# A new order of TensorE's work within a step, an earlier softmax, and the slope read from memory

## The chip, the core and the metric

The kernel runs on one core of one Trainium2 chip. The metric is device time in microseconds (us), the median of several executions. PE is TensorE, DVE is VectorE, ACT is ScalarE, POOL is GpSimd, SP is SyncE, which here only issues DMAs. PEld is TensorE's weight load.

## What is computed

Attention pooling of a recommender: for each of 2048 queries, a small network scores 200 keys of 128 values, a masked softmax turns the scores into weights, and the weights sum the keys. Everything is fp32. H is 64, L 200, D 128.

```python
qe = jnp.broadcast_to(q[:, None, :], k.shape)
feat = jnp.concatenate([qe, k, qe - k, qe * k], axis=-1)
h = feat @ W1 + b1
h = jnp.where(h >= 0, h, alpha[0] * h)
a = (h @ W2 + b2)[..., 0]
a = jnp.where(mask == 0, jnp.float32(NEG), a)
w = jax.nn.softmax(a, axis=-1)
return jnp.einsum('bl,bld->bd', w, k)
```

## The kernel before

**Tiles and groups.** A tile is 16 queries with their 200 keys each (128 partitions by 25 slices of 128); there are 128 tiles. Four tiles make a group, which shares one softmax. All engines run the same loop of steps `n` (136 of them): in step n TensorE works on the first layer of tile n, on the second layer (the scores) of tile n - 1, and on the pooling of tile m = n - 6 (`LAG`).

**First layer.** Four `pairs` per tile, p = 4n to 4n + 3, each 32 matmul instructions (16 fp32 matmuls) into one of three double banks of `hP`. The weights `weff` hold each query's own matrix; GpSimd makes them a tile ahead, in two operations (L414, L418), in two buffers. `first_layer(p)` (L200) runs the second half of pair p - 1 and the first half of pair p, so pair p is complete after `first_layer(p + 1)`. It waits until the pair p - 3 has been taken out of its bank (`act_done`), and for the first pair of a tile also for the transposed keys and for `weff_done`.

**Leaky rectifier.** ScalarE's `scale_pair(p)` (L462) writes slope * h + bias into `act`, two activations a pair, with the slope held in a register (L480) and the bias as one value per partition. VectorE's `activate(p)` (L531) takes the larger of that and `hP`, and counts `act_done`. VectorE also transposes the keys of coming tiles in four pieces, 768, 768, 768 and 896 wide (L529), one between each two maxima. All engines take their work strictly in the order written.

**Second layer.** `second_layer(n, k)` (L217), four fp32 matmuls, needs the pairs up to 4n + 2k + 1 and sums scores of four tiles into `scoreP`. `act` has one buffer per half k, which ScalarE may fill again after `score_done`.

**Softmax.** In the step with n mod 4 = 0 the scores of a group are complete. VectorE masks them into `logits` and takes the negated maximum (`mask_scores`, L540), ScalarE takes exp with its sum (L510) and refills `logits` for the next group (`fill`, L476). The probabilities go to DRAM and back in another layout: SyncE's `write_probs` and `read_probs`. GpSimd spreads them into `pool_w` (L453), in its queue between the weights of coming tiles.

**Pooling.** `pool_keys(m, j0, j1)` (L232): 25 slices, split as 12 (the head) and 13. In the late step (n mod 4 = 2, n > 6) `add_parts` (L245) stands in the head's place, and all 25 slices at the end. ScalarE copies the sums out (`parts`, L489, and `pooled`, L501).

**Loads.** SyncE waits for TensorE's count of instruction blocks (`block_begun`, every 256 TensorE instructions) and in each block issues the key loads for slots that have come free, and whatever of writing, reading, masks and output falls into that block (`write_at` and the like, in steps).

Of the kernel before, what the change touches and what calls it, by code (L numbers as in the profile page):

```python
# [7 lines left out]
I32 = mybir.dt.int32  # L8
ALU = mybir.AluOpType
ACT = mybir.ActivationFunctionType  # L10
# [7 lines left out]
TILES = B // SUB  # L18
GT = 4
# [27 lines left out]
def ge(eng, sem, value):  # L47
    if value > 0:
        eng.wait_ge(sem, value)


def attention_pooling(nc, r_q, r_k, r_mask, W1, b1, alpha, W2, b2, out):
# [9 lines left out]
    with ExitStack() as ctx:  # L62
# [96 lines left out]
        def _(pe):  # L159
# [57 lines left out]
            def second_layer(n, k):  # L217
                wait(act_done, PAIRS * n + 2 * k + 2)
                if n == 0 and k == 0:
                    wait(fold, 11)  # L220
                if n % GT == 0 and k == 0:
                    wait(scores_read, n // GT)
                t = HALVES * (n % GT) + k
                for a in range(QUADS):
                    mm = matmul(scoreP[QP * a:QP * a + HALF_Q, 0:L],
                                   w2win[:, HALF_Q - 2 - 2 * t:2 * HALF_Q - 2 - 2 * t],
                                   act[:, k, a, :], start=(t == 0), stop=(t == HALVES * GT - 1))
                    if a == 0 and in_new_block():
                        mm.then_inc(block_begun, 1)
                mm.then_inc(score_done, 1)  # L230
# [44 lines left out]
            for n in range(STEPS):  # L275
                step = (n, sent)
                m = n - LAG
                late = n > LAG and m % GT == 0
                if n <= TILES:
                    first_layer(PAIRS * n)  # L280
                if 0 <= n - 1 < TILES:
                    second_layer(n - 1, 0)
                if n < TILES:
                    first_layer(PAIRS * n + 1)
                if late and m <= TILES:
                    add_parts(m // GT - 1)
                if 0 <= m < TILES and not late:
                    pool_keys(m, 0, HEAD_J)
                if n < TILES:
                    first_layer(PAIRS * n + 2)  # L290
                if 0 <= n - 1 < TILES:
                    second_layer(n - 1, 1)
                if n < TILES:
                    first_layer(PAIRS * n + 3)
                if 0 <= m < TILES:

                    pool_keys(m, 0 if late else HEAD_J, J)

        @block.sync
        def _(sp):  # L300
# [37 lines left out]
            def first_at(place):  # L338

                return sum(at < place for at in begun)  # L340
# [16 lines left out]
                    sp.dma_start(out_rows[g, c], pooled[QP * c:QP * c + HALF_Q, g % 2, :]  # L357
                                 ).then_inc(out_done[g % 2], 16)


            write_at = [first_at(GT * (g + 1) + 1.05) - 1 for g in range(GROUPS)]
            mask_at = [first_at(GT * (g + 1) + 2.0) for g in range(GROUPS)]
            out_at = [first_at(GT * (g + 1) + LAG + 0.7) for g in range(GROUPS)]
            last = len(begun)
# [2 lines left out]
            for b, at in enumerate(begun):  # L367

                sp.wait_ge(block_begun, b + 1)
                for y in range(LOADS):  # L370
                    n, x = part // LOADS, part % LOADS
                    m = n - SLOTS
                    many = (math.floor(at) + AHEAD + 1) * LOADS - part > LOADS
                    early = x == 0 and m % GT > 0
                    free_at = m + LAG + 0.45 if early else m + LAG + 0.96
                    if n >= TILES or at < free_at or (y == LOADS - 1 and not many):
                        break
                    if early:

                        sp.wait_ge(head_done, m + 1 - m // GT)  # L380
                    else:
                        sp.wait_ge(part_done, m + 1)
                    load_part(n, x)
                    part += 1
                for g in range(GROUPS):
                    if write_at[g] + 1 == b:
                        read_probs(g)
                    if mask_at[g] == b and g + 2 < GROUPS:
                        sp.wait_ge(scores_read, g + 1)
                        load_mask(g + 2)  # L390
                    if out_at[g] == b:
                        write_out(g)
                    if write_at[g] == b and GT * (g + 1) < TILES:
                        write_probs(g)
            assert part == TILES * LOADS
            for g in range(GROUPS - 1):
                if out_at[g] == last and GT * (g + 1) + LAG < TILES:
                    write_out(g)
            write_probs(GROUPS - 1)
            read_probs(GROUPS - 1)  # L400
            for g in range(GROUPS):
                if out_at[g] == last and GT * (g + 1) + LAG >= TILES:
                    write_out(g)
            for x in range(2):
                sp.wait_ge(out_done[x], 16 * QUADS * (GROUPS // 2))
# [52 lines left out]
        @block.scalar  # L458
        def _(act_e):
            a_ = nc.scalar  # L460

            def scale_pair(p):  # L462

                if not 0 <= p < PAIRS * TILES:
                    return
                n, k, pair = p // PAIRS, p // 2 % 2, p % 2
                act_e.wait_ge(main_done, p + 1)
                if pair == 0:
                    ge(act_e, score_done, HALVES * (n - 1) + k + 1)
                for a in (2 * pair, 2 * pair + 1):  # L470
                    a_.activation(act[:, k, a, :], hP[:, 2 * (p % HSETS) + a % 2, 0:L], ACT.Identity,  # L471
                                  bias=biast[:, n, k, a:a + 1], scale=slope).then_inc(t_done, 1)

            def fill(g):

                a_.activation(logits[:], neg[:], ACT.Identity, bias=nshift[:, g:g + 1]).then_inc(logits_ready, 1)  # L476

            act_e.wait_ge(params_in, 6 * 16)
            slope = act_e.alloc_register("slope")
            a_.reg_load(slope, al[0:1, 0:1].bitcast(I32))  # L480
            a_.preload_act_table(ACT.Exp)
            act_e.wait_ge(bias_done, QUADS + 1)

            for n in range(STEPS):
                m = n - 1 - LAG
                if 0 <= m < TILES:
                    act_e.wait_ge(part_done, m + 1)
                    ge(act_e, pooled_done, m // GT)
                    a_.activation(parts[:, m % GT, :], poolP[:, 0:D], ACT.Copy).then_inc(parts_done, 1)  # L489
                scale_pair(PAIRS * n - 1)  # L490
                scale_pair(PAIRS * n)
                if n == 0:
                    act_e.wait_ge(fold, 11)
                    fill(0)
                if m % GT == GT - 1 and 0 <= m < TILES:

                    g = m // GT
                    act_e.wait_ge(pooled_done, g + 1)
                    act_e.wait_ge(inv_done, g + 1)
                    ge(act_e, out_done[g % 2], g // 2 * 16 * QUADS)  # L500
                    a_.activation(pooled[:, g % 2, :], poolP[:, D:2 * D], ACT.Copy,  # L501
                                  scale=inv_sum[:, g % 2:g % 2 + 1]).then_inc(pooled_moved, 1)
                scale_pair(PAIRS * n + 1)
                scale_pair(PAIRS * n + 2)
                g = n // GT - 1
                if n % GT == 0 and 0 <= g < GROUPS:
                    act_e.wait_ge(max_done, g + 1)
                    ge(act_e, probs_out, (g - 1) * 16)
                    ge(act_e, inv_done, g - 1)
                    a_.activation(expd[:, g % 2, :], logits[:], ACT.Exp, bias=neg_max[:],  # L510
                                  accum_out=exp_sum[:, g % 2:g % 2 + 1]).then_inc(exp_done, 1)
                    if g + 1 < GROUPS:
                        act_e.wait_ge(exp_done, g + 1)
                        fill(g + 1)

        @block.vector
        def _(dve):
# [75 lines left out]

            for n in range(STEPS):
                g = n // GT - 1
                transpose_piece(n + 1, 2)
                activate(PAIRS * n - 1)
                transpose_piece(n + 1, 3)
                activate(PAIRS * n)
                if n % GT == 1 and 0 <= g < GROUPS:  # L600
                    dve.wait_ge(exp_done, g + 1)
                    ge(dve, pooled_moved, g - 1)
                    v_.reciprocal(inv_sum[:, g % 2:g % 2 + 1], exp_sum[:, g % 2:g % 2 + 1]).then_inc(inv_done, 1)
                transpose_piece(n + 2, 0)
                activate(PAIRS * n + 1)
                if n % GT == 0 and 0 <= g < GROUPS:
                    mask_scores(g)
                transpose_piece(n + 2, 1)
                activate(PAIRS * n + 2)

# [19 lines left out]
```

## Time and profile before

| what | value |
|---|---|
| median of 3 runs | 919.58 us (919.26 to 923.77) |
| profiled execution | 919.26 us |
| its span, first to last instruction | 917.4 us |
| TensorE matmul busy | 847.1 us, 92% |
| VectorE busy | 763.8 us, 83% |
| ScalarE busy | 456.9 us, 50% |
| GpSimd busy | 656.3 us, 72% |
| DMA engines, key queue | 74.2% of the span |

Busy time is a mean over the whole span and matmuls overlap, so a busy TensorE may still be waiting between runs of matmuls. Lines of the profile name a group as line, engine, operation, output<-inputs. All matmuls have line L174, a helper, so they are told apart by the tile they write: `hP` first layer, `scoreP` second layer, `poolP` pooling. "x32" counts instructions; a bracket holds the idle time before and what ended it.

### The profile page before, as it was taken

Reading aid. Unit: us, or ns where it says so; the run is one execution under the profiler, and the core shown is the slowest. Engines: PE = TensorE matmul, PEld = TensorE weight load, DVE = VectorE, ACT = ScalarE, POOL = GpSimd, SP = SyncE. Lnnn points to the kernel's source line nnn. Section 1 sums busy time; section 2 is a strip of 40 time slices with the busy share of each in tenths; the row PEclk is TensorE's granted clock in tenths of the full one; section 3 lists DMA queues with packets and bytes.
Section 4 is the critical chain, followed back from the end, with each engine's and each line's share of the span. In section 5 each row is a group of like instructions: output and inputs, shape, how many; then the busy total and the mean of one; then the engine's idle time right before and its main releaser. Section 6 shows DMA issues by size and latency. Waiting matters only on the chain.

```text
span 917.4 us, 55564 instructions
## 1 busy us (share of the span) xinstructions
PE 847.1 (92%) x25216; PEld 542.6 (59%) x25216; DVE 763.8 (83%) x1143; ACT 456.9 (50%) x1281; POOL 656.3 (72%) x401
## 2 busy tenths in 40 slices
PE   1889999989999999999999999999999999999995
PEld 0546666655666666566666666655666566566664
DVE  4899888988889888788898888888888889888860
ACT  0355555545555555445555554555555455555551
POOL 2677877757877776877777777767787777787851
PEclk9799999999999999999999999999999999999999
DMA  8866788877788887778888876878888678888810
GB/s 240 327 236 204 254 256 267 268 238 241 230 257 261 263 269 251 229 223 257 259 265 269 255 250 213 276 246 264 256 265 276 214 245 261 259 264 271 256 53 12
DMA packets 85451, 222.47 MB, mean 243 GB/s; under 512 B 27360, under 2 KB 35552, under 8 KB 85216
## 3 DMA queue, kind: packets, MB, share of 16 engines
q1 hardware_dynamic: 85216, 218.93, 74.2%
q8 instruction: 198, 3.24, 1.4%
q14 instruction: 37, 0.30, 0.1%
HBM read 214.57 MB, written 4.33 MB: 239 GB/s over the span
## 4 chain that ended last, share of the span: by engine, by line
PE 86%; DVE 5%; issue 5%; ACT 1%; POOL 1%; DMA 1%; SPq 1%; POOLq 0%; ACTq 0%
PE hP L174 48%; PE poolP L174 26%; PE scoreP L174 12%; DVE keysT L529 3%; DVE act L537 2%; ACT act L471 1%; DMA keys<-in_r_q 1%; POOL weff L418 1%; POOL weff L414 0%; DVE keysT L583 0%; SPq L320 0%; SPq L317 0%; SPq L318 0%; POOL pool_w L453 0%; DVE biast L586 0%
## 5 line engine op out<-in xcount | busy, mean ns | idle before, releaser
L471 ACT ACTIVATE act<-hP,biast 128x200 f32<-128x200 f32 x1024 | 382.1, 424 | 377.9 <-PE hP L174 377.8
L174 PE MATMUL hP<-keysT,weff 32*64 32x200 f32 x16384 | 496.0, 343 | 31.5 <-issue 14.7
L529 DVE STREAM_TRANSPOSE keysT<-keys 128x768 f32<-128x768 f32 (+1 forms) x512 | 509.1, 995 | 0.0
L174 PEld LDWEIGHTS hP<-keysT,weff 32*64 32x64 f32 x16384 | 302.1, 132 | 181.9 <-issue 135.8
L537 DVE TENSOR_TENSOR act<-hP,act 128x400 f32<-128x400 f32 x512 | 283.1, 553 | 120.3 <-ACT act L471 117.7
L414 POOL TENSOR_TENSOR weff<-qX,wp 128x1024 f32<-128x1024 f32 x128 | 243.7, 1904 | 129.0 <-PE hP L174 113.1
L418 POOL TENSOR_TENSOR weff<-weff,wk 128x1024 f32<-128x1024 f32 x128 | 303.5, 2371 | 10.0
L174 PE MATMUL poolP<-keys,pool_w 128*16 128x128 f32 x6400 | 239.1, 275 | 11.3 <-issue 9.8
L174 PEld LDWEIGHTS poolP<-keys,pool_w 128*16 128x16 f32 x6400 | 172.5, 96 | 78.3 <-issue 74.9
L453 POOL TENSOR_TENSOR pool_w<-probs_k,own_b 128x400 f32<-128x400 f32 x128 | 111.1, 869 | 111.3 <-DMA probs_k<-probs_scratch 97.4
L174 PE MATMUL scoreP<-act,w2win 128*16 128x200 f32 x2048 | 138.1, 339 | 2.3 <-issue 1.8
L174 PEld LDWEIGHTS scoreP<-act,w2win 128*16 128x16 f32 x2048 | 33.8, 94 | 78.0 <-DVE act L537 40.5
L489 ACT ACTIVATE parts<-poolP 128x128 f32<-128x128 f32 x128 | 34.9, 273 | 55.3 <-PE poolP L174 55.3
L174 PE MATMUL poolP<-parts,place 128*128 128x128 f32 x256 | 37.0, 288 | 0.9 <-ACT parts L489 0.9
L174 PEld LDWEIGHTS poolP<-parts,place 128*128 128x128 f32 x256 | 31.0, 191 | 10.2 <-issue 10.2
L174 PE MATMUL hP<-qX,wq 32*64 32x256 f32 x64 | 4.0, 642 | 17.2 <-DVE wq L570 17.2
L501 ACT ACTIVATE pooled<-poolP,inv_sum 128x128 f32<-128x128 f32 x32 | 11.8, 368 | 13.2 <-PE poolP L174 13.2
L510 ACT ACTIVATE expd<-logits,neg_max 128x200 f32<-128x200 f32 x32 | 14.8, 461 | 2.5 <-DVE neg_max L550 2.4
L476 ACT ACTIVATE logits<-neg,nshift 128x200 f32<-128x200 f32 x32 | 14.8, 462 | 1.0
L174 PEld LDWEIGHTS hP<-qX,wq 32*64 32x64 f32 x64 | 1.8, 200 | 18.4 <-DVE wq L570 17.2
L544 DVE COPY_PREDICATED logits<-masks,scoreP 128x200 f32<-128x200 int32 x32 | 12.1, 377 | 0.7 <-PE scoreP L174 0.7
L550 DVE TENSOR_REDUCE neg_max<-logits 128x1 f32<-128x200 f32 x32 | 11.6, 361 | 1.1
(35 smaller groups left out, 29.5 us busy)
## 6 DMA issues: line engine op xcount, KB each, us to landing
keys<-in_r_k SPq DMA_DIRECT2D x256, 576.0 KB, 5.2
keys<-in_r_k SPq DMA_DIRECT2D x128, 448.0 KB, 5.1
probs_scratch<-expd SPq DMA_DIRECT2D x32, 100.0 KB, 4.2
masks<-in_r_mask SPq DMA_DIRECT2D x128, 12.5 KB
probs_k<-probs_scratch SPq DMA_DIRECT2D x128, 12.5 KB
out_rows<-pooled SPq DMA_DIRECT2D x128, 8.0 KB
keys<-in_r_q SPq DMA_DIRECT2D x4, 256.0 KB, 5.0
act<-in_L_rec_W SPq DMA_DIRECT2D x4, 128.0 KB, 6.3
```

The source lines that it names most:

```text
L174: return t_.matmul(*args, **flags)
L414: g_.tensor_tensor(weff[:, n % 2, :, :, :], qX[:, n, :, :].unsqueeze(3).broadcast_to([P, BQ, CD, H]), wp[:].unsqueeze(1).broadcast_to([P, ...
L418: g_.tensor_tensor(weff[:, n % 2, :, :, :], weff[:, n % 2, :, :, :], wk[:].unsqueeze(1).broadcast_to([P, BQ, CD, H]), ALU.add).then_inc(we ...
L453: g_.tensor_tensor(pool_w[:, m % 2, :, :], probs_k[:, g % 2, t, :].unsqueeze(2).broadcast_to([P, J, SUB]), own_b[:].unsqueeze(1).broadcast ...
L471: a_.activation(act[:, k, a, :], hP[:, 2 * (p % HSETS) + a % 2, 0:L], ACT.Identity, bias=biast[:, n, k, a:a + 1], scale=slope).then_inc(t_ ...
L476: a_.activation(logits[:], neg[:], ACT.Identity, bias=nshift[:, g:g + 1]).then_inc(logits_ready, 1)
L489: a_.activation(parts[:, m % GT, :], poolP[:, 0:D], ACT.Copy).then_inc(parts_done, 1)
L501: a_.activation(pooled[:, g % 2, :], poolP[:, D:2 * D], ACT.Copy, scale=inv_sum[:, g % 2:g % 2 + 1]).then_inc(pooled_moved, 1)
L510: a_.activation(expd[:, g % 2, :], logits[:], ACT.Exp, bias=neg_max[:], accum_out=exp_sum[:, g % 2:g % 2 + 1]).then_inc(exp_done, 1)
L529: v_.transpose(keysT[:, n % TBUF, j0 * D:j1 * D], keys[:, n % SLOTS, j0 * D:j1 * D]).then_inc(keysT_done, 1)
L537: v_.tensor_tensor(act[:, k, 2 * pair:2 * pair + 2, :], hP[:, bank:bank + 2, 0:L], act[:, k, 2 * pair:2 * pair + 2, :], ALU.max).then_inc( ...
L544: v_.copy_predicated(logits[:].rearrange("p (i j) -> p i j", i=KP), masks[:, g % 2, :].rearrange("p (i j) -> p i j", i=KP), scoreP[:, 0:L] ...
```

## The change

1. **TensorE's order in a step.** Before: `first_layer(4n)`, `second_layer(n - 1, 0)`, `first_layer(4n + 1)`, the pooling's head (or `add_parts`), `first_layer(4n + 2)`, `second_layer(n - 1, 1)`, `first_layer(4n + 3)`, the rest of the pooling. After: `first_layer(4n)`, `first_layer(4n + 1)`, the pooling's head (or `add_parts`), `second_layer(n - 1, 1)`, `first_layer(4n + 2)`, `first_layer(4n + 3)`, the rest of the pooling, `second_layer(n, 0)`. The k = 0 half of tile n is thus scored at the end of its own step.
2. **VectorE.** `mask_scores` goes from behind `activate(4n + 1)` to behind `activate(4n)`, and the reciprocal of the sum from the next step to behind `activate(4n + 1)` of this one.
3. **ScalarE.** exp and `fill` go from behind `scale_pair(4n + 2)` to behind `scale_pair(4n)`. The slope is read from `al[:]`, a column with one value for each partition, and no longer from a register.
4. **SyncE.** `write_probs` goes ahead of the key loads of its block, at the first block from 0.5 of the step on; `read_probs` follows behind the loads of the same block rather than of the next.

```diff
-                if n <= TILES:
+                if n < TILES:
                     first_layer(PAIRS * n)
-                if 0 <= n - 1 < TILES:
-                    second_layer(n - 1, 0)
-                if n < TILES:
                     first_layer(PAIRS * n + 1)
+                if n == TILES:
+                    first_layer(PAIRS * n)
...
-                if n < TILES:
-                    first_layer(PAIRS * n + 2)
                 if 0 <= n - 1 < TILES:
                     second_layer(n - 1, 1)
                 if n < TILES:
+                    first_layer(PAIRS * n + 2)
                     first_layer(PAIRS * n + 3)
...
+                if n < TILES:
+                    second_layer(n, 0)
...
-            write_at = [first_at(GT * (g + 1) + 1.05) - 1 for g in range(GROUPS)]
+            write_at = [first_at(GT * (g + 1) + 0.5) for g in range(GROUPS)]
...
                 sp.wait_ge(block_begun, b + 1)
+                for g in range(GROUPS):
+                    if write_at[g] == b:
+                        write_probs(g)
...
-                    if write_at[g] + 1 == b:
+                    if write_at[g] == b:
                         read_probs(g)
...
-                    if write_at[g] == b and GT * (g + 1) < TILES:
-                        write_probs(g)
...
-                                  bias=biast[:, n, k, a:a + 1], scale=slope).then_inc(t_done, 1)
+                                  bias=biast[:, n, k, a:a + 1], scale=al[:]).then_inc(t_done, 1)
...
-            act_e.wait_ge(params_in, 6 * 16)
-            slope = act_e.alloc_register("slope")
-            a_.reg_load(slope, al[0:1, 0:1].bitcast(I32))
```

TensorE's queue, one step, the first layer as `hP`, the second as `scoreP`, the pooling as `poolP` (16 fp32 matmuls are 32 instructions). Before, from F0:

```order
L174 MATMUL hP<-keysT,weff 64x200 x16
L174 MATMUL scoreP<-act,w2win 16x200 x4
L174 MATMUL hP<-keysT,weff 64x200 x16
L174 MATMUL poolP<-keys,pool_w 16x128 x12
L174 MATMUL hP<-keysT,weff 64x200 x16
L174 MATMUL scoreP<-act,w2win 16x200 x4
L174 MATMUL hP<-keysT,weff 64x200 x16
L174 MATMUL poolP<-keys,pool_w 16x128 x13
```

After, the same step; x32 is two first-layer calls:

```order
L174 MATMUL hP<-keysT,weff 64x200 x32
L174 MATMUL poolP<-keys,pool_w 16x128 x12
L174 MATMUL scoreP<-act,w2win 16x200 x4
L174 MATMUL hP<-keysT,weff 64x200 x32
L174 MATMUL poolP<-keys,pool_w 16x128 x13
```

Eight runs of one shape became six; the sixth, `scoreP` of `second_layer(n, 0)`, stands behind these five.

ScalarE's queue around the softmax. `parts` is the first work of a step, so eight `act` activations belong to one step. Before:

```order
L489 ACTIVATE parts<-poolP 128x128
L471 ACTIVATE act<-hP,biast 128x200 x8
L510 ACTIVATE expd,exp_sum<-logits,neg_max 128x200
L476 ACTIVATE logits<-neg,nshift 128x200
L489 ACTIVATE parts<-poolP 128x128
```

After:

```order
L485 ACTIVATE parts<-poolP 128x128
L470 ACTIVATE act<-hP,biast,al 128x200 x4
L496 ACTIVATE expd,exp_sum<-logits,neg_max 128x200
L475 ACTIVATE logits<-neg,nshift 128x200
L470 ACTIVATE act<-hP,biast,al 128x200 x4
L485 ACTIVATE parts<-poolP 128x128
```

exp and the refill now stand ahead of the activations of two pairs, 4n + 1 and 4n + 2.

## Rows read from the trace of the kernel before

**Rows 1.** the granted clock of the core: span, mean clock
```profile
core 0: 917.4 us, clock 0.992
```

**Rows 2.** the chain that ended last, shares of the span by line
```profile
by line: PE hP L174 48.4%; PE poolP L174 25.9%; PE scoreP L174 12.1%; issue 4.6%; DVE keysT L529 2.8%; DVE act L537 1.6%; ACT act L471 1.2%; DMA keys<-in_r_q 0.7%; POOL weff L418 0.5%; POOL weff L414 0.4%; DVE keysT L583 0.2%; SPq L320 0.2%
```

**Rows 3.** timeline, TensorE, one step: start us, us, engine line op out<-in xcount
```profile
460.56 0.93 PE L174 MATMUL hP<-keysT,weff 32*64 32x200 f32 x32
...
461.42 0.54 PE L174 MATMUL scoreP<-act,w2win 128*16 128x200 f32 x8
...
461.88 0.93 PE L174 MATMUL hP<-keysT,weff 32*64 32x200 f32 x32
...
462.75 0.85 PE L174 MATMUL poolP<-keys,pool_w 128*16 128x128 f32 x24
...
463.53 0.99 PE L174 MATMUL hP<-keysT,weff 32*64 32x200 f32 x32
...
465.77 1.05 PE L174 MATMUL poolP<-keys,pool_w 128*16 128x128 f32 x26
...
466.75 0.93 PE L174 MATMUL hP<-keysT,weff 32*64 32x200 f32 x32
```

**Rows 4.** the chain in order of time: start us, us, what
```profile
118.94 1.09 PE poolP L174 x8
149.37 1.63 PE poolP L174 x50
```

**Rows 5.** timeline of step 128, all engines
```profile
894.03 0.91 PE L174 MATMUL hP<-keysT,weff 32*64 32x200 f32 x16
...
894.87 0.54 PE L174 MATMUL scoreP<-act,w2win 128*16 128x200 f32 x8
895.01 0.74 ACT L471 ACTIVATE act<-hP,biast 128x200 f32<-128x200 f32 x2 [0.59 <-PE hP L174]
...
895.22 0.84 PE L174 MATMUL poolP<-keys,pool_w 128*16 128x128 f32 x24
895.78 0.57 DVE L537 TENSOR_TENSOR act<-hP,act 128x400 f32<-128x400 f32 x1 [1.26 <-ACT act L471]
896.41 0.13 PEld L174 LDWEIGHTS scoreP<-act,w2win 128*16 128x16 f32 x8 [0.63 <-DVE act L537]
```

**Rows 6.** timeline, the start of step 8
```profile
76.64 0.59 PE L174 MATMUL hP<-keysT,weff 32*64 32x200 f32 x16
```

**Rows 7.** timeline, TensorE and GpSimd, a late step and the next
```profile
365.98 0.87 POOL L453 TENSOR_TENSOR pool_w<-probs_k,own_b 128x400 f32<-128x400 f32 x1 [5.16 <-DMA probs_k<-probs_scratch]
...
367.61 1.70 PE L174 MATMUL poolP<-keys,pool_w 128*16 128x128 f32 x50
...
368.79 2.34 POOL L418 TENSOR_TENSOR weff<-weff,wk 128x1024 f32<-128x1024 f32 x1
...
371.24 0.94 PE L174 MATMUL hP<-keysT,weff 32*64 32x200 f32 x32 [1.92 <-issue]
```

**Rows 8.** timeline, VectorE, two maxima with the wide transpose between
```profile
462.31 0.58 DVE L537 TENSOR_TENSOR act<-hP,act 128x400 f32<-128x400 f32 x1 [0.36 <-ACT act L471]
...
463.82 0.54 DVE L537 TENSOR_TENSOR act<-hP,act 128x400 f32<-128x400 f32 x1
```

**Rows 9.** instructions by tile, ScalarE: duration ns min/median/max
```profile
L489 ACT ACTIVATE parts<-poolP x128: 254/277/278, 70.6 to 911.2; 128x128 f32<-128x128 f32 x128
...
L501 ACT ACTIVATE pooled<-poolP,inv_sum x32: 367/368/370, 93.5 to 912.8; 128x128 f32<-128x128 f32 x32
```

**Rows 10.** timeline, VectorE and ScalarE at the end of the step of rows 3
```profile
465.80 0.38 DVE L544 COPY_PREDICATED logits<-masks,scoreP 128x200 f32<-128x200 int32 x1
...
466.61 0.46 ACT L510 ACTIVATE expd<-logits,neg_max 128x200 f32<-128x200 f32 x1
...
467.56 0.26 ACT L489 ACTIVATE parts<-poolP 128x128 f32<-128x128 f32 x1
```

**Rows 11.** the page, costliest groups: VectorE's transposes, busy and mean ns, idle before
```profile
L529 DVE STREAM_TRANSPOSE keysT<-keys 128x768 f32<-128x768 f32 (+1 forms) x512 | 509.1, 995 | 0.0
```

More of the change, by code:

```diff
@@ L392, in _ @@
                         write_out(g)
-                    if write_at[g] == b and GT * (g + 1) < TILES:
-                        write_probs(g)
             assert part == TILES * LOADS
[L396 to L400, printed above, removed]
-            for g in range(GROUPS):
-                if out_at[g] == last and GT * (g + 1) + LAG >= TILES:
+            for g in range(GROUPS):
+                if write_at[g] == last:
+                    write_probs(g)
+                    read_probs(g)
+            for g in range(GROUPS):
+                if out_at[g] == last:
                     write_out(g)
@@ L494, in _ @@
                     fill(0)
[L495 to L504, printed above, removed]
                 g = n // GT - 1
@@ L514, in _ @@
                         fill(g + 1)
+                if m % GT == GT - 1 and 0 <= m < TILES:
+                    g = m // GT
+                    act_e.wait_ge(pooled_done, g + 1)
+                    act_e.wait_ge(inv_done, g + 1)
+                    ge(act_e, out_done[g % 2], g // 2 * 16 * QUADS)
+                    a_.activation(pooled[:, g % 2, :], poolP[:, D:2 * D], ACT.Copy,
+                                  scale=inv_sum[:, g % 2:g % 2 + 1]).then_inc(pooled_moved, 1)
+                scale_pair(PAIRS * n + 1)
+                scale_pair(PAIRS * n + 2)
         @block.vector
@@ L595, in _ @@
                 g = n // GT - 1
+                group = n % GT == 0 and 0 <= g < GROUPS
                 transpose_piece(n + 1, 2)
@@ L599, in _ @@
                 activate(PAIRS * n)
-                if n % GT == 1 and 0 <= g < GROUPS:
+                if group:
+                    mask_scores(g)
+                transpose_piece(n + 2, 0)
+                activate(PAIRS * n + 1)
+                if group:
                     dve.wait_ge(exp_done, g + 1)
@@ L603, in _ @@
                     v_.reciprocal(inv_sum[:, g % 2:g % 2 + 1], exp_sum[:, g % 2:g % 2 + 1]).then_inc(inv_done, 1)
[L604 to L607, printed above, removed]
                 transpose_piece(n + 2, 1)
```

## The prediction

> **What bounds the kernel now.** I read the span and clock first: 917.4 us at a granted clock of 0.992 [rows 1], so the clock takes nothing worth arguing about. The profiled execution took 919.26 us, 1.86 us more than its span and 0.3 us below the median; the sum is made against 919.26. Then the chain of work that ended last: the reader should see that 86% of it is TensorE (48.4 + 25.9 + 12.1) and 4.6% issue [rows 2]. TensorE sets the time, and VectorE and ScalarE count only where TensorE waits for them. Then the timeline of a step. Call the four `first_layer` calls of step n F0 to F3, the two `second_layer` calls S0 and S1, the two pieces of pooling Ph (12 slices) and Pt (13).
>
> From start to start, in rows 3: F 0.86, S 0.46, Ph 0.78, Pt 0.98 us. Four F, two S and one of each pooling piece make 4 x 0.86 + 2 x 0.46 + 0.78 + 0.98 = 6.13 us. The late step (n mod 4 = 2) has `add_parts` (1.09) for Ph and all 25 slices (1.63) for Pt [rows 4]: 7.10. An undisturbed group of four steps is 3 x 6.13 + 7.10 = 25.49 us. Measured, the 120 steps from the start of step 8 to that of step 128 take 894.03 - 76.64 = 817.4 us [rows 5, 6], 27.25 per group, so 1.76 us per group (52.7 in all) are stalls. Walking the 30 late steps in the timeline, from the start of the 50 pooling matmuls to the next F: 17.5 us of it lies there. One of the 30 [rows 7]: the pooling starts at 367.61 and is over 1.63 later, yet F starts at 371.24. GpSimd explains it: its in-order queue sat 5.16 us in `pool_w` for the probabilities, until 365.98, and so the second half of `weff` ends at 368.79 + 2.34 = 371.13, which F0 needs. The other 35.2 us are scattered pauses, many inside one run of matmuls, where the chain says issue [rows 2].
>
> **TensorE's new order.** F0 F1 Ph S1 F2 F3 Pt S0: the same matmuls. Two things could change in their own time. S followed by pooling, which has the same tile shape (128 rows, 16 columns), takes 0.35 (894.87 to 895.22) rather than 0.46 [rows 5], so pooling followed by S may also save 0.11, twice a step. And F after F may be shorter than 0.86, since no change of shape stands between; no undisturbed row shows one. Bounds: nothing to some 0.5 us per step. I count the 0.11 and leave F at 0.86, because, as the next part shows, TensorE then waits anyway.
>
> **The loop through ScalarE and VectorE.** A pair of activations starts 0.98 after the start of the F that finishes its matmuls, VectorE's maximum starts 0.77 later, TensorE may use it 0.63 after that (starts at 894.03, 895.01, 895.78, 896.41) [rows 5]. With the 896-wide transpose between, one maximum starts 1.51 after the other [rows 8].
>
> **The slope as an operand.** `scale` was a register and becomes `al[:]`, a column of one value per partition, in all 1024 activations of L471. The nearest rows: `parts` (128x128, constant scale) 277 ns, `pooled` (same shape, same source, per-partition scale) 368 ns [rows 9]: 91 ns for such an operand. L471 has one already, its bias. So the second costs between 0 (both fetched at once) and 91 ns each, 0 to 0.18 us per pair. I take 0.18, since those two are the only pair of the trace that differs by just this.
> The Trainium skill (ScalarE: Activation LUTs, What ACT_TABLE_LOAD costs) states that each per-partition pointer operand adds about 93 ns; the trace agrees for the first (91 ns), and no run here shows the second. By that rule the result is the forecast; by a free second operand it is the first rival.
>
> **A normal step after the change**, from the start of F0 at 0. Activations of pair 4n-1 at 0.98, maximum at 0.98 + 0.77 + 0.18 = 1.93, TensorE may use it at 2.56. F0, F1 and Ph are over at 1.72 + 0.67 = 2.39, so S1, which now stands right behind Ph, waits 0.17. F2 at 3.02. The maximum of pair 4n starts at 1.93 + 1.51 = 3.44, usable at 4.07; F2 is over at 3.88, so F3 waits until 4.07, over at 4.93. Pt 0.87, S0 at 5.80 (its pair 4n+1 is ready: activations at 4.00, usable at 5.58), next F0 at 6.26. Before, this loop had room: F3 came at 0.86 + 0.46 + 0.86 + 0.78 + 0.86 + 0.46 = 4.28, the maximum was usable at 3.89. So the normal step goes from 6.13 to **6.26**.
>
> **The step with the softmax** (n mod 4 = 0). Mask and maximum move ahead on VectorE, behind the maximum of pair 4n: from 3.44 + 0.46 = 3.90 (the scores are there: S1 from 2.56 takes 0.46, which leaves 0.9). exp starts 0.81 after the mask [rows 10]: 4.71. It stands on ScalarE ahead of pair 4n+1 now, with the refill of `logits` behind it, and the next ScalarE work starts 0.95 after exp [rows 10]: 5.66 instead of 4.00. Maximum at 5.66 + 0.77 + 0.18 = 6.61, usable at 7.24, for which S0 at the end of the step waits from 5.80. Next F0 at 7.24 + 0.46 = **7.70**. Before, mask came 5.24 and exp 6.05 after the step's start [rows 3, 10], behind pair 4n+2, and nothing waited: 6.13. In this step the change puts 1.4 us of softmax work in the way of the one pair that the next S needs. The reciprocal, moved into this step, is behind that maximum and delays nothing TensorE waits for.
>
> **The late step.** F0, F1, then 1.09: S1 at 2.81, F2 at 3.27, F3 at 4.13, pooling at 4.99, 1.63 - 0.11 = 1.52, S0 at 6.51, end **6.97** instead of 7.10.
>
> **SyncE's queue.** The write of the probabilities goes ahead of the key loads of its block, and the read follows in the same block rather than one block later; a block is 256 instructions of some 388 in a step, 4.0 us. The exp is 1.3 us earlier as well. 5.3 us earlier against an average stall of 0.6 and the 2.0 us of the one shown [rows 7]: the 17.5 us should go. Queued behind the new waits of SyncE (for exp, then for the write) are the key loads of the block, up to some 2 us late. Cover: VectorE's transposes never wait for keys in this trace (0.0 us idle before 512 of them) [rows 11], and a slot is refilled 1.5 steps (9 us) ahead of its first transpose. Priced at nothing; if delayed loads run into instruction fetches, perhaps a pause of 1 us per group.
>
> **The sum.** Group: 7.70 + 2 x 6.26 + 6.97 = 27.19 against 25.49, +1.70, times 30 = +51.0. The wait for `weff` is gone: -17.5. Of the 35.2 us of scattered pauses I let a third (11.7) fall into waits that are there anyway: 1.4 us in one step of four, 0.17 and 0.19 in the others. Start: one more softmax step before step 8, +1.4. End: one pair on the way to the last softmax, +0.2. Together +23.4 on 919.26: **942.7 us**. F after F run faster would not shorten the normal step, which waits at both places; no hidden pauses at all would add 12.
>
> **Rivals.**
> 1. The second operand is free. Then 0.18 goes twice from the softmax step and once from two others, 0.72 per group, 21.6 in all: 921. With F after F faster too (F0 to F2 by some 0.13 each), the late step loses up to 0.24 more, 7 in all: 914. The new order would pay, and the kernel be the same or **faster**: from 943, or 936 with that gain, down to 919 takes 0.14 to 0.20 us per pair less, so it decides at a second operand of almost nothing, under 0.04 us per pair. For it: the register value had to come from somewhere too. Against: the 91 ns [rows 9]. Chance 0.12.
> 2. The probabilities still come late, or the delayed key loads meet instruction fetches: the stall stays (+17.5) or pauses of 1 us per group come (+30): 955 to 975. For it: SyncE now waits twice within a block. Against: 5.3 us of new lead. Chance 0.13.
> 3. ScalarE's delay is cushioned more than I see (exp and refill overlap, or a price between the bounds, 0.09 per pair): 924 to 932. Chance 0.13.
> 4. The forecast's own neighbourhood, 932 to 955: 0.62.
>
> **How the numbers follow.** The likeliest case gives 943. From 926 to 960 lie case 4, most of case 3 and a part of case 2: 0.8. About 0.5%, 4.6 us, is what a measurement here can tell from no change. Slower by more: cases 2 and 4 and most of 3, 0.86. Within 0.5%: half of case 1 and the edge of case 3, 0.07. Faster: the other half, 0.07.
>
> **What would show it.** Duration of the activations near 516 ns and pairs of 0.93; F0 to F0 of 6.2 to 6.3 in normal steps, 7.7 after the softmax, under 7.0 in late ones; S0 waiting some 1.4 us for VectorE's maximum once per group; no wait for `weff` behind the 50 pooling matmuls; GpSimd's wait for the probabilities near zero. Activations of 425 ns would make it wrong, and so would softmax steps below 7 us.

## The result, and the profile after

| | median | range of runs |
|---|---|---|
| before | 921.67 us | 919.26 to 924.95, 4 runs |
| after | 945.74 us | 941.32 to 948.64, 4 runs |

The ratio is 1.0259 (95% interval 1.0212 to 1.0305): slower, 943 forecast. The profiled execution of after has a span of 944.5 us against 917.4, 27.1 more, at the same granted clock of 0.992. In what follows a ratio is taken from undisturbed executions alone and a median from all, so the two can differ by up to 1%.

The chain that ended last, after:

```profile
by line: PE hP L174 29.4%; PE poolP L174 16.0%; issue 15.2%; DVE act L533 12.3%; PE scoreP L174 8.8%; ACT act L470 8.5%; DVE keysT L525 3.2%; ACT expd L496 1.9%; DVE neg_max L546 1.2%; DVE logits L540 1.1%; DMA keys<-in_r_q 0.6%; DVE keysT 
```

TensorE had 86% of it before [rows 2] and has 54% now; VectorE's maxima (L533), ScalarE's activations (L470) and the softmax have come in. A kernel bound by TensorE became one bound by a loop through three engines.

A step with the softmax in the timeline, TensorE, ScalarE and VectorE (start us, us, engine line op out<-in xcount, idle before):

```profile
471.79 1.65 PE L174 MATMUL hP<-keysT,weff 32*64 32x200 f32 x64
...
472.76 1.75 ACT L470 ACTIVATE act<-hP,biast,al 128x200 f32<-128x200 f32 x4 [0.93 <-PE hP L174]
...
473.37 0.85 PE L174 MATMUL poolP<-keys,pool_w 128*16 128x128 f32 x24
473.72 0.57 DVE L533 TENSOR_TENSOR act<-hP,act 128x400 f32<-128x400 f32 x1 [0.39 <-ACT act L470]
...
474.35 0.54 PE L174 MATMUL scoreP<-act,w2win 128*16 128x200 f32 x8
...
475.24 0.54 DVE L533 TENSOR_TENSOR act<-hP,act 128x400 f32<-128x400 f32 x1
475.70 0.37 DVE L540 COPY_PREDICATED logits<-masks,scoreP 128x200 f32<-128x200 int32 x1
...
476.50 0.46 ACT L496 ACTIVATE expd<-logits,neg_max 128x200 f32<-128x200 f32 x1 [1.99 <-DVE neg_max L546]
...
476.69 1.05 PE L174 MATMUL poolP<-keys,pool_w 128*16 128x128 f32 x26
...
477.45 1.73 ACT L470 ACTIVATE act<-hP,biast,al 128x200 f32<-128x200 f32 x4
478.39 0.57 DVE L533 TENSOR_TENSOR act<-hP,act 128x400 f32<-128x400 f32 x1 [0.88 <-ACT act L470]
...
479.02 0.53 PE L174 MATMUL scoreP<-act,w2win 128*16 128x200 f32 x8 [1.28 <-DVE act L533]
...
479.49 0.57 PEld L174 LDWEIGHTS hP<-keysT,weff 32*64 32x64 f32 x32 [0.33 <-issue]
```

Read it from 471.79 as zero: mask at 3.91, exp at 4.71, ScalarE's next pair at 5.66, its maximum at 6.60, S0 at 7.23, next F0 at 7.70. The forecast had 3.90, 4.71, 5.66, 6.61, 7.24 and 7.70. The row of S0 names its releaser: 1.28 us idle until VectorE's maximum.

The waits, after (engine line, releaser: us in total, times, longest):

```profile
PEld scoreP L174 <- DVE act L533: 80.8, 127, 2.6
...
PE scoreP L174 <- DVE act L533: 43.6, 60, 2.3
...
POOL pool_w L452 <- DMA probs_k<-probs_scratch: 22.8, 10, 8.0
```

Matmuls of the second layer waited 43.6 us for VectorE's maximum; before it was 0.4. GpSimd waits 22.8 us for the probabilities in all; before, one such wait alone was 5.16 [rows 7]. And the activations, duration in ns as min/median/max:

```profile
L470 ACT ACTIVATE act<-hP,biast,al x1024: 497/517/527, 29.2 to 920.8; 128x200 f32<-128x200 f32 x171
```

**Where the 27.1 us lie.** "Undisturbed" below is the length of a step that recurs to within 0.01 us in most or the shortest of its 30 instances; what a group of four steps takes beyond that I call pauses.

| us per group | undisturbed steps (softmax, next, late, last) | sum | measured | pauses |
|---|---|---|---|---|
| before | 6.13, 6.13, 7.10, 6.13 | 25.49 | 27.25 | 1.76 |
| after | 7.70, 6.22, 6.88, 6.22 | 27.02 | 28.02 | 1.00 |

Thirty groups: +45.9 of undisturbed length, -22.8 of pauses. The start up to step 8 is 2.1 us longer (78.7 against 76.6), the end after the start of step 128 1.7 longer (25.1 against 23.4).

### The profile page after: what moved, and what is told of

The parts are those of the page before. It is cut to its first block, busy times and chain, and to the rows that moved or that the text cites. A ratio compares the mean times of both kernels' runs of the same rounds, so it can differ in the third digit from the quotient of the medians.

```text
span 944.5 us, 55534 instructions
## 1 busy us (share of the span) xinstructions
PE 832.5 (88%) x25216; PEld 557.3 (59%) x25216; DVE 768.4 (81%) x1143; ACT 533.8 (57%) x1281; POOL 656.0 (69%) x401
## 4 chain that ended last, share of the span: by engine, by line
PE 54%; DVE 18%; issue 15%; ACT 11%; DMA 1%; SPq 0%; POOL 0%; DVEq 0%; ACTq 0%; POOLq 0%
PE hP L174 29%; PE poolP L174 16%; DVE act L533 12%; PE scoreP L174 9%; ACT act L470 8%; DVE keysT L525 3%; ACT expd L496 2%; DVE neg_max L546 1%; DVE logits L540 1%; DMA keys<-in_r_q 1%; DVE keysT L579 0%; SPq L320 0%; SPq L317 0%; SPq L318 0%; POOL pool_w L452 0%
## 5 line engine op out<-in xcount | busy, mean ns | idle before, releaser
L470 ACT ACTIVATE act<-hP,biast,al 128x200 f32<-128x200 f32 x1024 | 459.5, 515 | 293.2 <-PE hP L174 287.6
L174 PE MATMUL hP<-keysT,weff 32*64 32x200 f32 x16384 | 468.3, 340 | 23.9 <-issue 15.2
L174 PEld LDWEIGHTS hP<-keysT,weff 32*64 32x64 f32 x16384 | 308.5, 131 | 178.9 <-issue 103.1
L533 DVE TENSOR_TENSOR act<-hP,act 128x400 f32<-128x400 f32 x512 | 284.4, 556 | 141.1 <-ACT act L470 135.2
L174 PE MATMUL poolP<-keys,pool_w 128*16 128x128 f32 x6400 | 241.5, 275 | 13.5 <-issue 12.0
L174 PE MATMUL scoreP<-act,w2win 128*16 128x200 f32 x2048 | 154.4, 338 | 49.5 <-DVE act L533 43.6
L452 POOL TENSOR_TENSOR pool_w<-probs_k,own_b 128x400 f32<-128x400 f32 x128 | 111.3, 870 | 34.7 <-DMA probs_k<-probs_scratch 22.8
L174 PEld LDWEIGHTS scoreP<-act,w2win 128*16 128x16 f32 x2048 | 49.4, 95 | 87.6 <-DVE act L533 80.8
```

The lines of the kernel that those rows point to most:

```text
L174: return t_.matmul(*args, **flags)
L452: g_.tensor_tensor(pool_w[:, m % 2, :, :], probs_k[:, g % 2, t, :].unsqueeze(2).broadcast_to([P, J, SUB]), own_b[:].unsqueeze(1).broadcast ...
L533: v_.tensor_tensor(act[:, k, 2 * pair:2 * pair + 2, :], hP[:, bank:bank + 2, 0:L], act[:, k, 2 * pair:2 * pair + 2, :], ALU.max).then_inc( ...
```

## The experiments

Twelve kernels besides; five of them (n1 to n4, h3) leave out key bytes, so they compute with stale keys and serve to measure only. First two parts of the change undone, alone and together, and one part made alone. All four ran on one chip, where before took 921.1 us.

**a1, the register back in the changed kernel.**

```diff
-                                  bias=biast[:, n, k, a:a + 1], scale=al[:]).then_inc(t_done, 1)
+                                  bias=biast[:, n, k, a:a + 1], scale=slope).then_inc(t_done, 1)
```

> The changed kernel with the slope back in a register; all orders as changed. Theory (the column costs 0.09 us an activation, on a loop that TensorE waits for): activations back to 425 ns; softmax step 7.70 - 2 x 0.18 = 7.34, normal step 6.22 - 0.18 = 6.04, late step 6.88 to about 6.72; 0.87 us per group of four steps, 26 us, plus 1 at the start: 919 us, range 914 to 925. Rival (ScalarE is busy 57% of the time, so longer activations hide and the order alone did the harm): 940 to 946.

Measured 939.9 us, ratio to before 1.0127 (1.0055 to 1.0198). The total is the rival's, the steps are the theory's. Its undisturbed steps are 7.33, 6.04, 6.69, 6.04, which is the forecast to 0.03 us, and the activations are back at 423 ns; but pauses rose from 1.00 to 1.75 us per group. The column's price is real and most of it did not come back: by the ratios 12 us of the 27 that the steps gave.

**a2, exp, refill and reciprocal back in their places.**

```diff
                 scale_pair(PAIRS * n + 1)
                 scale_pair(PAIRS * n + 2)
+                g = n // GT - 1
+                if n % GT == 0 and 0 <= g < GROUPS:
+                    act_e.wait_ge(max_done, g + 1)
...
```

> The changed kernel with exp and the refill of the logits back behind pair 4n+2 on ScalarE, and the reciprocal back in the next step; mask and maximum stay early, slope in the column, TensorE's and SyncE's order as changed. Theory (exp and refill hold up pair 4n+1, for which S0 waits 1.35 us): that wait shrinks to some 0.3, since mask and maximum (0.69 us on VectorE) still stand ahead of the maximum of pair 4n+1: softmax step 7.70 to about 6.5, 31 times 1.2 = 37, less 5 for pauses that no longer fall into the wait: 914 us, range 905 to 920. Rival (the loop through VectorE gives the time and exp's place is hidden behind it): above 935.

Measured 934.7 us, 1.0112 (1.0064 to 1.0160). Again the step is as forecast (softmax step 6.53, expected 6.5) and the kernel is not: pauses 1.83.

**a3, both.**

> Both of the above. Theory: the two add up. Normal 6.04, softmax about 6.4, late 6.72: 25.2 per group against 27.0 of the changed kernel, 55 us, less 7 for pauses that come out of hiding: 898 us, range 888 to 906, which is below both kernels. Rival (one bound behind both, so that taking away one uncovers the other): no lower than 912.

Measured 927.6 us, 1.0063 (1.0015 to 1.0110). Undisturbed 6.35, 6.04, 6.69, 6.04, sum 25.13, less than before has; pauses 2.55. The profiled execution, 934.9 us, was one of the longer ones. The steps became 1.89 us per group shorter than in the changed kernel, 57 us, and by the ratios (1.0063 against 1.0259) 18 us of them came through; the forecast was 898 us.

**b1, the column alone in the kernel before.**

```diff
-                                  bias=biast[:, n, k, a:a + 1], scale=slope).then_inc(t_done, 1)
+                                  bias=biast[:, n, k, a:a + 1], scale=al[:]).then_inc(t_done, 1)
```

> The kernel before with one change, the slope as a column. Theory (in the old order F3 comes 4.28 us after the step's start and its maximum is usable at 3.89, so 0.18 us fits in): activations 515 ns, all steps' undisturbed lengths as before (6.13, 7.10), total 919 to 926. Rival (a price per activation that shows wherever it stands): 0.18 us in each of the four pairs of a step is 92 us, in one of them 23: 942 or more.

Measured 921.4 us, 0.9989 (0.9946 to 1.0032). The activations take 513 ns and the steps stay at 6.13 and 7.10. The longer activations cost nothing in an order that leaves F3 0.39 us of room (4.28 against 3.89); in one that leaves none, 0.18 us per pair show in full as a step's length.

So the theory of the steps stood, and a new question took its place: what are the pauses, and why do they grow when the steps shrink? A row of each kind from a3, TensorE and SyncE's queue:

```profile
866.65 3.68 SPq L303 DMA_DIRECT2D keys<-in_r_k  x4
...
867.27 1.61 PE L174 MATMUL hP<-keysT,weff 32*64 32x200 f32 x58
...
870.76 0.56 PE L174 MATMUL hP<-keysT,weff 32*64 32x200 f32 x6 [1.89 <-issue]
```

Sixty-four matmuls of one kind stop after 58, a place where the profile shows nothing that they wait for, while four key loads are being issued. And the windows around it (us, busy by engine, granted clock, DMA share, GB/s):

```profile
867.00:871.00 4.00, 2.11 (x69) 1.41 (x64) 3.63 (x7) 1.73 (x5) 2.53 (x2) 1.00 0.88 277
871.00:875.00 4.00, 4.00 (x54) 2.69 (x56) 0.95 (x2) 0.37 (x1) 3.37 (x3) 0.59 0.95 335
```

The DMA engines are busy 0.88 and 0.95 of these windows, against 0.71 over the whole run, and after this pause the granted clock falls to 0.59 for a stretch. That is the exception: of 25 stops of over 0.9 us between steps 8 and 128 of a3, three are followed by such a drop within 2 us. The next four kernels ask whether the loads do it, or SyncE's new order, or TensorE's own. Before took 925.3 us on their chip.

**n1 and n2, before and after without most of the key bytes.**

```diff
-                    load_part(n, x)
+                    c0 = LOAD_CUT[x] * D
+                    sp.dma_start(keys[:, n % SLOTS, c0:c0 + 8],
+                                 k_tiles[n][:, c0:c0 + 8]).then_inc(keys_in[n % LANES][x], 16)
```

> The kernel before, with the key loads after the first ten tiles cut to 8 of their 1152 or 896 columns; every wait and instruction stays, the keys computed on are stale. Theory (the scattered pauses are instruction fetches that queue behind key loads, and the probabilities are late because they queue there too): all 52.7 us above the undisturbed steps go, steps of 6.13 and 7.10 throughout, 866 us, range 862 to 872. Rival (pauses belong to TensorE's own order or to fixed fetch times): above 890.

> The changed kernel with the same cut. Theory: its undisturbed steps throughout, 7.70, 6.22, 6.88, 6.22, so 945.7 less 30.3 of pauses: 914 us, range 910 to 920, and 48 above the other kernel without key loads. This is what the new orders and the column cost once loads disturb neither. Rival (half of the loss is from SyncE's later key loads): the two kernels less than 30 us apart.

Measured 868.8 us (868.1 to 870.9) and 916.6 us (915.5 to 920.0). Pauses 0.01 us per group in both; 29 of the 30 late steps of n1 are 7.10, without a wait for `weff`. The difference is 47.8 us: that is the price of the change by itself, and 24 of it were won back in the real kernels by what loads do to both.

**c1, a3 with SyncE's old order.**

```diff
-            write_at = [first_at(GT * (g + 1) + 0.5) for g in range(GROUPS)]
+            write_at = [first_at(GT * (g + 1) + 1.05) - 1 for g in range(GROUPS)]
...
```

> The variant with register and late exp (a3, 927.6 us; undisturbed steps as forecast, 25.1 per group, but pauses of 2.6 us per group instead of 1.0), and SyncE's order put back to that of before. Theory S (the new write and read of the probabilities hold back key loads, which then meet instruction fetches in a heap): pauses fall by a third or more, 900 to 912 us. Theory P (a denser TensorE leaves less time to fetch instructions between loads, whatever SyncE's order): 920 to 932 us, with the wait for weff back in the late steps.

Measured 928.1 us, 0.9999 (0.9944 to 1.0055); pauses 2.28, GpSimd's wait for the probabilities back at 110 us. Theory S, which wanted 900 to 912 us, falls: most of the pauses are not SyncE's doing.

**c2, TensorE's new order alone in the kernel before.**

```diff
                 if n < TILES:
                     first_layer(PAIRS * n)
                     first_layer(PAIRS * n + 1)
...
+                if n < TILES:
+                    second_layer(n, 0)
```

> The kernel before with TensorE's new order alone (softmax, SyncE and the register as before). Undisturbed steps by the loop: 6.04 normal and softmax (mask and exp behind the pairs that S0 needs), 6.7 late: 24.8 per group against 25.5, 20 us less. Theory S (pauses come from SyncE's new order): the 20 us stay, 898 to 905 us. Theory P (a denser TensorE pauses more): 912 to 925 us, pauses above 2.2 us per group.

Measured 931.8 us, 0.9966 (0.9911 to 1.0021). The forecast of theory P was 912 to 925 us: the median is above it, the ratio gives 922. Undisturbed 6.07, 6.04, 6.70, 6.04, the shortest of all, 24.85, and the largest pauses, 2.76, in a profiled execution of 931.7 us, some 10 us longer than the middle of those behind the ratio. The order saves 0.64 us per group and cannot keep it.

The last four, before at 924.1 us on their chip:

**n3, a3 without most of the key bytes.** The edit is that of n1 and n2.

> The variant with register and late exp (927.6 us with its loads), with the key loads cut to 8 columns as in the two runs before. Theory (its undisturbed steps are 6.35, 6.04, 6.70, 6.04, and everything above is pauses made by loads): 25.1 x 30 plus some 104 for start and end, 858 us, range 853 to 864, which is 10 below the kernel before with the same cut (868.8). Rival (the new order has pauses of its own): 870 or more.

Measured 857.6 us (855.8 to 860.0), pauses 0.00: 11 us below n1. The new order of TensorE, with the register and exp in its old place, is the faster program if loads are out of the way.

**h3, a3 with half the columns of each load.**

```diff
-                    load_part(n, x)
+                    c0 = LOAD_CUT[x] * D
+                    half = (LOAD_CUT[x + 1] * D - c0) // 2
+                    sp.dma_start(keys[:, n % SLOTS, c0:c0 + half],
+                                 k_tiles[n][:, c0:c0 + half]).then_inc(keys_in[n % LANES][x], 16)
```

> The same variant, with half of the columns of each key load instead of 8: 288 or 224 KB a load, same number of loads. Theory (instruction fetches queue behind loads; TensorE pauses where the loads ahead of a fetch last longer than TensorE's 4 us of work per block of 256 instructions): halved loads pass in time and nearly all pauses go, 858 to 868 us. Rival (a price for each load or descriptor, whatever its size): the pauses stay, above 900; a price in proportion to bytes: about 892.

Measured 861.6 us (859.5 to 864.5), pauses 0.13. As many loads, as many descriptors, half the bytes: 95% of the pauses are gone, so it is neither a price per load nor one in proportion to bytes. The waits labelled issue in front of first-layer matmuls, in a3 and in h3:

```profile
PE hP L174 <- issue: 33.9, 44, 1.9
```

```profile
PE hP L174 <- issue: 2.5, 3, 1.6
```

**The pauses are late instructions.** Each trace also holds the transfers that bring TensorE's own program, on a queue apart from the keys. In a3 (transfers, MB, share of the 16 DMA engines' time):

```profile
q8 instruction: 198, 3.24, 1.4%
```

Each is 16 KiB. TensorE executes 25216 matmuls and as many weight loads, so one transfer holds a block of 256 instructions. Laid beside TensorE's matmuls, one transfer at a time, they give this for a3 between steps 8 and 128:

- All stops of TensorE of over 0.15 us, 53.1 us in all, stand at the first matmul of such a block, or one beside it; none stands elsewhere.
- The 54 stops of over 0.3 us end 1.2 to 1.6 us after the transfer of their block has ended. Only 13% of the time lies 1.2 to 1.8 us behind the end of a transfer.
- A transfer takes 1.0 us with small and with full loads. What differs is when it begins, counted from the first matmul of the block before: 0.64 us in the median with 4 KB loads (n3), 0.89 with half loads (h3), 1.71 and up to 5.0 with full ones (a3).
- Of the 173 transfers, 101 began less than 2 us into the block before, and one of these was followed by a stop of over 0.3 us. Of the 44 that began after 2.5 us, 41 were.

The same holds of the two kernels compared. In the changed one the stops labelled issue, 26.0 us, all stand at block starts; in the one before 16.6 us do, and the other 16.0 us all stand before the F0 behind a late step, 0.1 us after the end of `weff`.

A block lasts about 4.1 us, and a transfer and the time behind it take 2.2 to 2.6, so a transfer that begins later than some 1.5 to 1.9 us (an estimate from these numbers) holds TensorE up. The stops account for 53 of a3's 76 us of pauses; the rest stays open, but for some 5 us that the three stretches at the lower clock can explain. SyncE issues its key loads when a block begins, just when the next block's transfer is due; no run issued them at another moment of the block.

**n4, the changed kernel with the register, without most of the key bytes.**

> The changed kernel with the register, key loads cut to 8 columns. Theory: steps 7.33, 6.04, 6.70, 6.04 as in the run with loads (a1), no pauses: 0.91 us per group less than the changed kernel with the same cut (916.6), 889 us, range 885 to 893. So the column costs 27 us where nothing disturbs, and the 6 to 8 us measured with loads are what pauses leave of it. Rival (the column costs 8 us): 908.

Measured 889.8 us (888.3 to 892.3): 26.8 below n2. This is the column's price in the changed kernel, undisturbed.

**b2, SyncE's new order alone in the kernel before.**

```diff
-            write_at = [first_at(GT * (g + 1) + 1.05) - 1 for g in range(GROUPS)]
+            write_at = [first_at(GT * (g + 1) + 0.75) for g in range(GROUPS)]
...
+                for g in range(GROUPS):
+                    if write_at[g] == b:
+                        write_probs(g)
```

> The kernel before with SyncE's new order alone: the write of the probabilities ahead of the key loads of the first block from 0.75 of the step on, the read behind the loads of the same block. The exp stays where it was (6.0 us after the step's start). Theory: pool_w for the new group starts at 13.5 us instead of 15.3 after the softmax step's start, and the wait for weff in the late steps (17.5 us) mostly goes; but what TensorE gains is partly taken by more pauses, since the loads stay: 908 to 919 us. Rival (the wait's 17.5 us are won in full): 900 to 905. Rival (no gain, pauses take it all): 920 to 926.

Measured 925.0 us, 0.9995 (0.9926 to 1.0065): the rival without a gain. `pool_w` starts 14.4 us after the softmax step on average, not 13.5, and GpSimd still waits 71.7 us for the probabilities (97.4 before). The write left later, 8.1 instead of 7.2 us after the step's start, because the block it waits for often begins after exp is done. The late steps stay at 7.95 on average. This run is not the SyncE part of the change word for word: it writes from 0.75 of the step on, where the change has 0.5. So a write from 0.75 on is worth nothing here, and it does not follow that the changed kernel needed the earlier exp to lose its wait for `weff`. GpSimd's waits in a3 and in c1 decide that; both have exp in its old place and differ in SyncE's order alone:

```profile
POOL pool_w L452 <- DMA probs_k<-probs_scratch: 29.6, 22, 7.6
```

```profile
POOL pool_w L452 <- DMA probs_k<-probs_scratch: 110.0, 31, 7.6
```

In a3 exp starts 5.8 us after the softmax step's start on average, the write 6.8 and `pool_w` 13.0, and behind no late step does F0 start right behind the end of `weff`. In c1 the same three are 5.7, 6.7 and 15.5, and 19 of 30 do. It is SyncE's order with the write from 0.5 on that emptied the wait, with exp early or late.

Side by side, all with the full loads unless said:

| kernel | undisturbed | pauses | group | median us |
|---|---|---|---|---|
| after | 27.02 | 1.00 | 28.02 | 945.7 |
| a1 register | 26.11 | 1.75 | 27.86 | 939.9 |
| a2 exp late | 25.86 | 1.83 | 27.69 | 934.7 |
| before | 25.49 | 1.76 | 27.25 | 921 to 925 |
| b1 column | 25.49 | 1.74 | 27.23 | 921.4 |
| b2 SyncE | 25.49 | 1.96 | 27.45 | 925.0 |
| a3 both | 25.13 | 2.55 | 27.68 | 927.6 |
| c1 both, old SyncE | 25.13 | 2.28 | 27.41 | 928.1 |
| c2 TensorE's order | 24.85 | 2.76 | 27.61 | 931.8 |
| h3 half the loads | 25.13 | 0.13 | 25.26 | 861.6 |

Undisturbed, group and pauses are those of one profiled execution each. Those of a3 and c2 took 8 and 10 us more than the middle of the executions behind the ratios, some 0.3 us per group, and single executions of before went down to 910.5 us. With full loads the undisturbed group spans 2.2 us, the measured one 0.8, and no profiled one gets below 27.2: with the loads of one group, 4 tiles of 1.64 MB, pauses fill most of what shorter steps leave. Late transfers fit that, since shorter steps make shorter blocks, which the same lateness exceeds by more. No version with full loads beats the kernel before beyond the noise; c2 comes nearest, with a ratio of 0.9966 (0.9911 to 1.0021).

## Why the prediction was right, and where it was off

- **The bound before** (TensorE, 6.13 and 7.10, 1.76 us of stalls per group, 17.5 us of them behind GpSimd's wait for the probabilities): n1 shows it, since without the key bytes exactly the stalls go and nothing else.
- **The second per-partition operand costs as much as the first**: 517 against 423 ns in a1, 94 ns, and overlap does not hide it: one activation starts 0.42 us after the other where it was 0.33, so a pair takes 0.93. By the steps it costs 27.02 - 26.11 = 0.91 us per group, five times 0.18, and n4 against n2 gives 26.8 us for the kernel. The first rival, a free operand, fell with it.
- **The normal step**: 6.22, forecast 6.26. F after F is shorter than 0.86, as the row at 471.79 shows: 1.58 for two with a wait in them, and 1.54 at the least. It gains nothing here, as forecast, since the loop through VectorE sets the step: in the undisturbed step from 521.11, F0 and F1 take 1.54 instead of 1.72, and S1 starts 2.56 after F0 and F2 3.02, both as forecast. The 0.04 comes behind that, in the hand-offs from F2 to the next F0: Pt starts at 4.90 instead of 4.93.
- **The softmax step**: 7.70, forecast 7.70, by the waits named. a2 takes it to 6.53.
- **The late step**: 6.88, forecast 6.97. Here F0 and F1 in 1.58 instead of 1.72 do show. The forecast had no wait in this step (F3 at 4.13, the maximum usable at 4.07); with F2 earlier, F3 waits for the maximum, which took back 0.06 and puts this step on the loop too. So the column costs 0.19 here as well (6.69 in a1), in a step that the sum of the first rival left out.
- **The wait for `weff`**: gone, as forecast. Of 30 late steps one still has F0 within 0.1 us behind the end of `weff`. The lead was smaller than forecast: on average the read of the probabilities leaves 9.0 us after the softmax step's start instead of 11.7, 2.7 earlier, and `pool_w` starts 1.6 earlier, where the forecast had 5.3. It was enough. And the earlier exp, part of that lead, was not needed (a3).
- **SyncE's later key loads**: priced at nothing, and c1 against a3 bears that out to within some 7 us: the ratios are 0.9999 and 1.0063, each to the kernel before on its own chip.
- **The step that failed is the treatment of the pauses.** I let a third of 35.2 us hide in new waits, -11.7. In the sum 35.2 became 30.0, -5.2, and, worse, the reason was the wrong one. I took pauses for scattered events with a length of their own. They are what a late block of instructions lacks to TensorE's pace: they shrink when steps get longer, by exp or by the column, and grow when steps get shorter (1.00, 1.75, 1.83 and 2.55 us per group in after, a1, a2 and a3). It did little harm here because the undisturbed group got longer by 1.53 rather than the 1.70 forecast, an error of 5 us the other way: 6.5 too little for pauses and 5.1 too much for steps. For a change that shortens steps the same reasoning misses grossly: my expectations for a1, a2 and a3 were off by 20 to 30 us, each with every step's length right.
- **The end**: forecast +0.2, measured +1.7. The first pooling of the last group ran at half speed:

```profile
928.84 3.00 PE L174 MATMUL poolP<-keys,pool_w 128*16 128x128 f32 x50 [1.39 <-POOL pool_w L452]
```

```profile
928.80:932.30 3.50, 3.04 (x54) 2.33 (x58) 0.00 (x0) 0.28 (x1) 1.12 (x2) 0.54 0.08 16
```

Before, the same pooling stood behind 1.25 us of idle instead of 1.39 and took 1.70 us at a granted clock of 1.00. That is 1.3 of the 1.7 us, and chance: this pooling stands behind 1.23 to 1.52 us of idle in all 14 profiles, and the granted clock fell with it in two, after and n4 (ends of 25.1 and 24.8 us); the other twelve ends take 23.3 to 23.6. Where it did not fall, n2 against n1, the end is 0.26 longer (23.60 against 23.34), as forecast. The start was 2.1 longer rather than 1.4; but b2, before and b1, whose steps are equally long, reach step 8 at 76.5, 76.6 and 79.6 us, so this one pair cannot tell the two values apart.

## What to carry to other kernels

Where an engine in a loop has room, work added to it is free (b1), and the same work in a loop without room is paid once per turn (n4 against n2): find the room by walking one step through all engines, to hundredths, before putting anything ahead of the pair that the next wait needs. Do not treat the difference between measured and undisturbed time as a constant or as a share: take the suspected traffic away once, and see whether it is noise or a second bound. Here the loads added 7% (27.25 against 25.49), and they took most of every gain in the steps. Where a stop is labelled issue and lies inside a run of like instructions, look for the transfer of the engine's own instructions before asking what the instructions wait for.

## What the runs showed of the hardware

- TensorE's instructions come in transfers of 16 KiB, 256 instructions, and a late transfer stops it inside a run of like matmuls, labelled issue. In a3 every stop of over 0.15 us stands at the start of such a block, and those of over 0.3 us end 1.2 to 1.6 us behind its transfer.
- Large loads in flight go with later transfers, not longer ones (1.0 us each): they begin 1.71 us into the block before in the median with loads of 576 KB, 0.89 with 288 KB, 0.64 with 4 KB, with the same number of loads, and the pauses per group are 2.55, 0.13 and 0.00 us. What holds the start of a transfer back stays open.
- Matmuls of one tile shape follow each other more closely than those of two. Before, a first-layer call of 32 stands between other kinds, and the next starts 0.86 us after it; two in a row take 1.54 at the least. Second-layer matmuls followed by pooling take 0.35 instead of 0.46, and 24 pooling matmuls followed by the second layer 0.67 instead of 0.78. The Trainium skill (TensorEngine Tiling (Array Packing), Key Properties) says that changing the tiling mode drains TensorE; the traces agree with that, at a price of 0.1 to 0.2 us for each change here.
- A stop can cost twice, when the granted clock falls behind it: 0.54 and 0.59 in the two windows shown, one level of the two (1.2 GHz instead of 2.4) for most of each, after an idle of 1.39 and 1.89 us. It mostly does not: 22 of the 25 stops of over 0.9 us in a3 had no such drop.
